# One addition a tile in place, a mean-free W_out, and weight preparation moved between engines

### Which function is being tuned?

```python
xn = (x - mean(x)) / sqrt(var(x) + 1e-5)                 # over the 256 features

# branch 1, on xn
x_inner, z = split(xn @ W_in.T, 2)                       # 512 features each
x_conv = silu(causal_conv4(x_inner) + conv_b)            # one filter a feature, along time
h_t = 0.95 * h_(t-1) + x_conv_t                          # along time
s_C = second half of x_conv @ W_x.T                      # 16 states
y = h * (s_C @ exp(B_log).T) * silu(z)
resid = xn + y @ W_out.T
ln = (resid - mean(resid)) * rsqrt(var(resid) + 1e-5) * ln_g + ln_b

# branch 2, on xn: both operands rounded to a 6-bit grid in blocks of 32
ffn = dequantised(xn) @ dequantised(W_ffn).T + ffn_b

out = x + ln + ffn
```

### Which lines change?

- xn and x now lie side by side in one tile `rows`, in three buffers. One addition on VectorE adds a whole PSUM bank to both, in place.
- W_out has the mean over its output features taken off before it is split, so that y @ W_out has no mean over the features; as xn has none either, resid has none. The sum of rows, its mean and nmr2 are left out, and the variance comes from the squares alone.
- In the second normalisation GpSimd multiplies by ln_g first; then comes the factor rstd2 on ScalarE, and VectorE adds. In the last batch one fused operation a tile on VectorE does the factor and the addition.
- The output is stored from `rows`; the fourth batch of x is loaded in halves, each after the store of that half of batch 0.
- w_in_low goes from VectorE to GpSimd. The work on B, W_x, W_out and the FFN weight stands later in the order.
- The loop over the middle steps is written out.

The diff, cut to its core (semaphores, tile names in unchanged operations, and blank lines are left out):

```diff
+        rows = sb("rows", [P, XS, 2, NT, DM])
         mv = sb("mv", [P, NT, 2])
         bn6 = sb("bn6", [P, NT, 6])
...
-        rstd1 = sb("rstd1", [P, XS, NT])
         nmr1 = sb("nmr1", [P, NT])
-        rstd1_now = sb("rstd1_now", [P, NT])
-        xn = sb("xn", [P, NT, DM])
+        rstd1 = sb("rstd1", [P, NT])
         xd = sb("xd", [P, HT, DM])
         amax = sb("amax", [P, NT * NBLK])
         s64 = sb("s64", [P, NT * NBLK])
...
+        def xn_of(b):
+            return rows[:, b % XS, 0, :, :]
+        def x_of(b):
+            return rows[:, b % XS, 1, :, :]
+        w_in_f = xn_of(1).rearrange("p (k a) n -> p k (a n)", k=KM)
+        w_out_f = xn_of(2)[:, 0:4, :]
+        w_ffn_nat = xn_of(2)[:, 4:6, :]
...
@@ -310,18 +310,11 @@
         def is_last(b):
             return isinstance(b, int) and b == LAST
-        def of_half(op):
...
-            def store(b, g):
-                sp.wait_ge(out_ready, 2 * b + g + 1)
-                sp.dma_start(out[b, half(g), :].rearrange("(t p) d -> p t d", p=P),
...
-            for i, pair in enumerate(PAIRS):
-                if i == 1:
-                    store(LAST, 0)
-                sp.wait_ge(pair_done, i + 1)
-                sp.dma_start(out[LAST, pair.start * P:pair.stop * P, :].rearrange("(t p) d -> p t d", p=P),
...
+            def store(b, i):
+                cols = groups(b)[i]
+                sp.wait_ge(out_ready, group_count(b, i))
+                sp.dma_start(out[b, cols.start * P:cols.stop * P, :].rearrange("(t p) d -> p t d", p=P),
+                             x_of(b)[:, cols, :]).then_inc(stored, 16)
+            for b in range(NB):
+                for i in range(len(groups(b))):
+                    store(b, i)
+                    if b == 0:
+                        sp.wait_ge(stored, 16 * (i + 1))
+                        sp.dma_start(x_of(XS)[:, tiles(i), :], x_tiles(XS, i * HT, HT)).then_inc(x3_loaded[i], 16)
+            sp.wait_ge(stored, 16 * (2 * NB + 1))
...
                 wait(pool, rstd1_ready, n)
-                wait(pool, xn_ready, NT * (b - 1) + HT * (g + 1))
                 wait(pool, nm1_ready, n)
-                pool.tensor_tensor(nmr1[:, cols], nm1[:, cols], rstd1_now[:, cols], ALU.mult).then_inc(nmr1_ready, 1)
-                pool.tensor_copy(rstd1[:, b % XS, cols], rstd1_now[:, cols]).then_inc(rstd1_kept, 1)
+                pool.tensor_tensor(nmr1[:, cols], nm1[:, cols], rstd1[:, cols], ALU.mult).then_inc(nmr1_ready, 1)
             @of_batch
             def conv_tap0(b, c):
...
+            def rstd_2(b, i):
+                cols = groups(b)[i]
+                n = cols.stop - cols.start
+                wait(pool, ve2_ready, group_count(b, i))
+                wait(pool, out_ready, 2 * (b - 1) + min(i, 1) + 1)
+                pool.tensor_tensor(rstd2[:, cols], ve2[:, cols], minus_half[:, 0:n], ALU.pow).then_inc(rstd2_ready, 1)
+            @of_batch
+            def scale_g(b, i):
+                cols = groups(b)[i]
+                n = cols.stop - cols.start
+                wait(pool, sq_done, NT * b + cols.stop)
+                pool.tensor_tensor(xn_of(b)[:, cols, :], xn_of(b)[:, cols, :],
+                                   g_row[:, :].unsqueeze(1).broadcast_to([P, n, DM]), ALU.mult).then_inc(scaled_ready, 1)
...
+            def w_in_low(h):
+                cols = slice(h * DI, (h + 1) * DI)
+                pool.wait_ge(w_in_hi_ready, h + 1)
+                pool.tensor_tensor(w_in_lo[:, :, cols], w_in_f[:, :, cols], w_in_hi[:, :, cols].bitcast(F32),
+                                   ALU.subtract).then_inc(w_in_lo_ready, 1)
+            def centre_w_out():
+                pool.wait_ge(w_out_summed, 1)
+                chain(pool.tensor_scalar(w_out_sum[:, :], w_out_sum[:, :], -1.0 / DM, None, ALU.mult))
+                pool.tensor_tensor(w_out_f, w_out_f, w_out_sum[:, :].unsqueeze(2).broadcast_to([P, NCH, DM]),
+                                   ALU.add).then_inc(w_out_centred, 1)
             def w_out_low():
                 pool.wait_ge(w_out_hi_ready, 1)
                 pool.tensor_tensor(w_out_lo[:, :, :], w_out_f, w_out_hi[:, :, :].bitcast(F32),
                                    ALU.subtract).then_inc(w_out_lo_ready, 1)
-            def prepare_bias():
+            def split_bias():
                 chain(pool.memset(ones_f, 1.0))
                 pool.tensor_copy(ones_r[:, :], ones_f)
@@ -496,6 +479,8 @@
                 chain(pool.tensor_tensor(bias_a, bias_a, bias_b, ALU.add))
                 chain(pool.tensor_copy(bias_hi[:, :], bias_a))
                 chain(pool.tensor_tensor(bias_b, bias_a, bias_hi[:, :].bitcast(F32), ALU.subtract))
+            def place_bias():
                 chain(pool.tensor_scalar(bias_b, bias_b, ident[:, 1:2], None, ALU.mult))
                 chain(pool.tensor_scalar(bias_a, bias_hi[:, :].bitcast(F32), ident[:, 0:1], None, ALU.mult))
                 pool.tensor_tensor(bias_rows[:, :], bias_a, bias_b, ALU.add).then_inc(bias_ready, 1)
@@ -508,11 +493,15 @@
                 gate(here, 2)
                 scale_g(prev, 0)
                 if first(nxt):
...
+                    w_in_low(1)
+                    place_bias()
+                    centre_w_out()
+                dequantise(here, 0)
+                if first(here):
                     w_out_low()
-                dequantise(here, 0)
                 gate(here, 3)
                 dequantise(here, 1)
                 y_low(here, 0)
@@ -528,9 +517,8 @@
                 conv_tap0(nxt, 3)
             every_step(pool, step)
-            rstd_2_pair(0)
-            scale_g_half(LAST, 0)
-            rstd_2_pair(1)
...
             def normalise(b, g):
                 wait(act, nmr1_ready, 2 * b + g + 1)
-                wait(act, rstd1_kept, 2 * b + g + 1)
-                wait(act, tn_ready, 2 * (b - 1) + g + 1)
-                wait(act, xq_ready, 2 * (b - 1) + g + 1)
+                if b == 1:
+                    act.wait_ge(w_in_lo_ready, 2)
+                if b == 2:
+                    act.wait_ge(w_out_lo_ready, 1)
+                    act.wait_ge(wd_t_ready, 1)
+                wait(act, out_ready, 2 * (b - XS) + g + 1)
                 for t in range(g * HT, (g + 1) * HT):
-                    act.activation(xn[:, t, :], x_in[:, b % XS, t, :], ACT.Identity, bias=nmr1[:, t:t + 1],
-                                   scale=rstd1[:, b % XS, t:t + 1]).then_inc(xn_ready, 1)
+                    act.activation(xn_of(b)[:, t, :], x_of(b)[:, t, :], ACT.Identity, bias=nmr1[:, t:t + 1],
+                                   scale=rstd1[:, t:t + 1]).then_inc(xn_ready, 1)
...
+            def squares(b, i):
+                cols = groups(b)[i]
+                for t in range(cols.start, cols.stop):
+                    wait(act, taken, NT * b + t + 1)
+                    if t >= 2:
+                        wait(act, sq_done, NT * b + t - 1)
+                    act.activation(sq_out[:, t % 2, :], xn_of(b)[:, t, :], ACT.Square,
+                                   accum_out=ssq[:, t:t + 1]).then_inc(sq_done, 1)
                 wait(act, sq_done, NT * b + cols.stop)
-                act.activation(ve2[:, cols], ssq[:, cols], ACT.Copy, scale=1.0 / DM ** 3,
+                wait(act, rstd2_ready, 2 * (b - 1) + min(i, 1) + 1)
+                act.activation(ve2[:, cols], ssq[:, cols], ACT.Copy, scale=1.0 / DM,
                                bias=LN_EPS).then_inc(ve2_ready, 1)
...
+            def norm_2(b, i):
+                if b < LAST:
+                    cols = groups(b)[i]
+                    wait(act, scaled_ready, group_count(b, i))
+                    wait(act, rstd2_ready, group_count(b, i))
+                    for t in range(cols.start, cols.stop):
+                        act.activation(xn_of(b)[:, t, :], xn_of(b)[:, t, :], ACT.Copy,
+                                       scale=rstd2[:, t:t + 1]).then_inc(norm_ready, 1)
...
                 normalise(nxt, 1)
                 silu_z(here, 3)
                 xn_high(nxt, 0)
-                if first(nxt):
-                    b_exponential()
-                    mask_b()
                 xn_high(nxt, 1)
                 y_high(here, 0)
-                if first(nxt):
-                    w_ffn_high()
                 y_high(here, 1)
                 xd_high(here, 0)
                 y_high(here, 2)
                 if first(nxt):
                     w_in_high(1)
+                    w_x_high()
+                    b_exponential()
+                    mask_b()
                 y_high(here, 3)
                 xd_high(here, 1)
-                if first(nxt):
-                    w_x_and_out_high()
                 taps(nxt, 0)
                 squares(prev, 1)
                 taps(nxt, 1)
+                taps(nxt, 2)
                 norm_2(prev, 1)
-                taps(nxt, 2)
                 silu_x(nxt, 0)
                 silu_z(nxt, 0)
                 silu_x(nxt, 1)
+                if first(nxt):
+                    w_ffn_high()
```

(123 more changed lines are left out.)

98 lines of the change are left out of this document (22 added, 76 removed).

### Where does the old version spend its time?

The page is one execution under the profiler, slowest core; times in us unless marked ns, Lnnn a source line. Parts: engine busy times, 40 slices in busy tenths (PEclk is TensorE's granted clock), DMA queues, the critical chain, the costliest instruction groups (busy, mean ns, idle before and its releaser), DMA issues.

```text
span 247.7 us, 3799 instructions
## 1 busy us (share of the span) xinstructions
PE 210.5 (85%) x1252; PEld 173.6 (70%) x1252; DVE 208.8 (84%) x335; ACT 159.5 (64%) x258; POOL 178.1 (72%) x127
## 2 busy tenths in 40 slices
PE   0346998395999999999999999999999999479960
PEld 0235786153689896887898968878979678379950
DVE  3998499969869999599999998999999789945355
ACT  2695785386685645957898369678983750872540
POOL 1529567995765499966986899988869996853162
PEclk9999999979799999999999999999999999759995
DMA  7985000000000000000620200010002000200105
GB/s 230 266 258 169 1 0 3 0 1 0 0 3 0 1 3 1 0 3 0 165 91 0 85 0 0 0 67 18 3 0 85 0 3 0 85 0 33 56 0 169
DMA packets 10773, 11.12 MB, mean 45 GB/s; under 512 B 648, under 2 KB 10120, under 8 KB 10760
## 3 DMA queue, kind: packets, MB, share of 16 engines
q1 hardware_dynamic: 9488, 9.96, 12.7%
q10 hardware_dynamic: 1272, 0.99, 1.5%
HBM read 6.76 MB, written 4.19 MB: 44 GB/s over the span
## 4 chain that ended last, share of the span: by engine, by line
PE 43%; POOL 18%; issue 13%; DVE 12%; ACT 7%; DMA 3%; POOLq 1%; SPq 0%; DVEq 0%; ACTq 0%
PE slot L763 7%; PE slot L764 6%; PE slot L765 6%; POOL hy_rows L412 5%; POOL xc L404 4%; DVE xc L1004 4%; PE slot L759 4%; PE obank L857 4%; PE obank L864 4%; PE obank L856 4%; DMA rs<-L_attn_W_in 3%; POOL rs L463 2%; PE obank L763 2%; PE obank L764 2%; PE obank L765 2%
## 5 line engine op out<-in xcount | busy, mean ns | idle before, releaser
L763 PE MATMUL slot<-xn_hi,w_in_lo 128*128 128x512 f32 x128 | 53.6, 419 | 3.3 <-DVE xn_lo L993 2.0
L764 PE MATMUL slot<-xn_lo,w_in_hi 128*128 128x512 f32 x128 | 52.4, 409 | 0.0
L765 PE MATMUL slot<-xn_hi,w_in_hi 128*128 128x512 f32 x128 | 52.2, 408 | 0.0
L404 POOL TENSOR_TENSOR xc<-xc,tap 128x1021 f32<-128x1021 f32 x16 | 39.7, 2481 | 10.8 <-DVE xc L1004 10.5
L412 POOL TENSOR_TENSOR hy_rows<-hy_rows,sz 128x1024 f32<-128x1024 f32 x16 | 33.8, 2111 | 16.9 <-DVE hy_rows L1033 16.9
L1004 DVE SCALAR_TENSOR_TENSOR xc<-slot,cw,xc 128x1023 f32<-128x1023 f32 (+1 forms) x32 | 40.4, 1261 | 5.2 <-ACT tap L630 5.0
L1033 DVE TENSOR_TENSOR_SCAN hy_rows<-decay,xc 128x1024 f32<-128x1024 f32 x16 | 40.1, 2505 | 1.5 <-ACT xc L642 1.5
L763 PEld LDWEIGHTS slot<-xn_hi,w_in_lo 128*128 128x128 f32 x128 | 25.4, 198 | 11.6 <-DVE xn_lo L993 3.0
L857 PE MATMUL obank<-w_out_hi,y_hi 128*128 128x256 f32 x128 | 32.7, 287 | 0.0
L856 PE MATMUL obank<-w_out_lo,y_hi 128*128 128x256 f32 x128 | 32.6, 287 | 0.0
L765 PEld LDWEIGHTS slot<-xn_hi,w_in_hi 128*128 128x128 f32 x128 | 25.2, 197 | 6.2
(11 more groups left out here) (105 smaller groups left out, 496.3 us busy)
## 6 DMA issues: line engine op xcount, KB each, us to landing
y<-fx SPq DMA_DIRECT2D x7, 512.0 KB, 2.9
x_in<-L_attn_x SPq DMA_DIRECT2D x3, 1024.0 KB, 5.9
x_in<-L_attn_x SPq DMA_DIRECT2D x2, 512.0 KB, 4.3
rs<-L_attn_W_in SPq DMA_DIRECT2D x2, 512.0 KB, 9.5
fx<-L_attn_W_out SPq DMA_DIRECT2D x1, 512.0 KB, 12.4
y<-fx SPq DMA_DIRECT2D x2, 256.0 KB, 2.1
fx<-L_ffn_weight ACTq DMA_DIRECT2D x1, 256.0 KB, 5.3
xc<-L_attn_B_log ACTq DMA_DIRECT2D x1, 256.0 KB
```

The lines of the kernel that those rows point to most:

```text
L404: pool.tensor_tensor(xc[:, c, TAPS - 1:], xc[:, c, TAPS - 1:], tap0[:, c % 2, 0:n], ALU.add).then_inc(conv_ready, 1)
L763: pe.matmul(dst, w_lo, m_hi, start=first, stop=False)
L764: pe.matmul(dst, w_hi, m_lo, start=False, stop=False)
L765: return pe.matmul(dst, w_hi, m_hi, start=False, stop=last)
```

### What were the times without the change?

| what | before |
|---|---|
| device time, median of 3 (lowest to highest) | 248.26 us (247.86 to 248.48) |
| the profiled execution: its time; its span | 249.63 us; 247.7 us |
| busy: PE, DVE | 210.5 us, 208.8 us |
| busy: ACT, POOL | 159.5 us, 178.1 us |
| PE busy in 24:36, 36:48, 48:60, 60:72 us | 12.00, 8.11, 9.52, 10.10 us |
| scale_g on POOL, 128x1024 (L463) | x7, mean 2506 ns |
| nmr2 on POOL, 128x4 (L444) | x7, mean 775 ns |
| w_out_low on POOL, 128x1024 (L486) | x1, 2400 ns |
| the read of take's sum, 128x1 on DVE (L1068) | x32, mean 82 ns |
| w_in_low on DVE, 128x1024 (L1089) | x2, mean 1310 ns |

### What was predicted before the run?

The prediction took TensorE to bound the middle, leaving gains only in head and tail: 1.2 + 1.0 + 0.5 = 2.7 us, from 248.3 to 245.6 us, with a range from 242.0 to 249.0 us.

### What happened to the run time?

| what | before | after |
|---|---|---|
| device time, median (lowest to highest) | 248.26 us (247.86 to 248.48) | 260.46 us (258.95 to 260.87) |
| the profiled execution's span | 247.7 us | 259.0 us |
| busy: PE, DVE | 210.5, 208.8 us | 212.7, 203.6 us |
| busy: ACT, POOL | 159.5, 178.1 us | 150.2, 184.1 us |

What follows compares the result with a forecast made beforehand.

Steps and rivals of the forecast that it cites:

- Middle: 0: Middle of the kernel: about 2 us a batch off VectorE and normalise about 3 us later, together saving 0 us.
- rival: norm_2's wait holds transposes 2 us in two or three batches, head's gain lost: 250.5 us; slower by over 0.3%: chance 0.18.
- The delay: Middle: norm_2 waits for GpSimd's scale_g, after rstd_1 and a gate, so normalise comes about 3 us later.
- The slack: Middle: TensorE's transposes have little slack for the later normalise; no size was given.
- TensorE sets the pace in the middle, so work taken from the others is worth little: TensorE is busy in nearly every stretch from 72 to 204 us, so relieving other engines there gains little.
- Head: 1.2 us saved: Start: moving ScalarE's work on B brings the first projection up to 4 us earlier; GpSimd's longer queue leaves 1.2 us.
- The described part: Head: xn_hi's second half and first projection up to 4 us earlier; GpSimd's queue before its first convolution addition about 30 us.
- A tile's addition takes 0.7 us: Middle, VectorE: one addition over 512 columns takes 0.7 us, replacing 0.47 + 0.42 us and a 0.08 us read.
- Tail: 1.0 us before the last matmul and 0.5 us after it: End: no nmr2 and shorter takes save about 1 us; after the last matmul, fewer operations save 0.5 us.

### Why was the prediction wrong?

The prediction was 245.6 us, with a range from 242.0 to 249.0 us; 260.46 us was measured.

**The main cause** is one wait in ScalarE's order. The change lets GpSimd multiply by ln_g first, and ScalarE's second normalisation (`norm_2`) wait for it. GpSimd comes to that multiplication only after two powers and a gate for the next batch. ScalarE stood idle for 5.84 us there in the first full step and for 7.60 us in the second, and the eight tiles of the next batch's first normalisation and a silu of z stood behind it. TensorE, which had been busy without a break, then waited for both. In the two full steps the time from one batch's last transposes to the next's went from 49.5 and 49.4 us to 54.0 and 56.3 us: 11.4 us together. The span grew by 11.3 us, since the 2.15 us that the start lost and the 2.2 us that the end won cancel. With the old order put back for the first half of the batches alone the kernel took 248.14 us. With the new order kept and that one operation moved behind what does not need it, it took 249.0 us. The kernel before, with a similar wait added and nothing else, took 255.84 us instead of 248.7 us in the same runs.

**The step that failed: "Middle: 0".** The prediction named this very mechanism, said that normalise would come about 3 us later and that TensorE's transposes had little slack, and then set the term to zero without a sum; 11.4 us were measured. As its rival it priced it at 2 us in each of two or three batches, and gave 250.5 us; by its own terms (246.8 us without the head's gain, and 4 to 6 us) that is 250.8 to 252.8 us, still far too little. One size was wrong, one was not worked out, and one term was missing. Times within a step are counted from ScalarE's copy of the preceding batch's last transposes.

- The delay. norm_2 began at 99.64 us before and at 107.76 us after; of these 8.1 us 2.15 us were already there at the start of the step, so 6.0 us came in the step, not 3. In the second step it was 8.2 us. The trace of before held this size: in it GpSimd ended the same multiplication 6.5 us after norm_2 had begun in the first full step, and 8.0 us after in the second. A delay of 3 us needs GpSimd to be 3.5 us earlier. It began the multiplication earlier, at 33.0 us into the step (104.33 - 71.31) instead of 34.5 us (103.70 - 69.16), but it took 3.40 instead of 2.40 us, so that it ended only half a microsecond earlier; in the second step it ended 0.1 us later. The nmr2 product that was removed had taken 1.88 us there only because it overlapped a scan of VectorE (elsewhere it took 0.20 us); after, the first power took that place and 2.89 us.
- The slack. It was little, as the prediction said, and it did not cover the delay. In the first full step the silu of z ended 5.6 us later in the step, and TensorE's product behind it came 3.5 us later: 2.1 us were slack. In the second step it ended 7.3 us later, and 1.7 us were slack. The trace of before shows it: norm_2, eight tiles and silu_z(3) lie end to end on ScalarE from 99.64 to 106.57 us, and TensorE came to that product at 108.70 us.
- The clock, for which the prediction had no term. The same matmuls of the two full steps kept TensorE busy 4.0 us longer than before. Behind the first hole, from 116 to 120 us, the mean granted clock was 0.57. In the second TensorE was busy only 0.79 us of the 4 us from 164 us, and from 168 to 172 us the granted clock was 0.50, the lower of its two levels (1.2 GHz). In the chain of waits, the eight transposes at 171.82 us took 1.90 us, and those at 115.10 us, ahead of the first fall, 1.02 us. So a hole in TensorE's work cost more than its length: 7.4 us of the 11.4 us were waiting, 4.0 us the lower clock.

**"TensorE sets the pace in the middle, so work taken from the others is worth little"**: right, and more than I made of it. Without the wait the two full steps took 49.17 and 49.65 us, against 49.46 and 49.42 us before the change. An engine that is busy without a break can only lose, so a new wait on a path to it should have been priced first.

**"Head: 1.2 us saved"**: wrong in sign, the start lost 2.15 us in the two profiled executions. The described part held: the second half of xn_hi began at 16.60 instead of 18.21 us, TensorE's first projection at 18.98 instead of 20.47 us, and GpSimd's first convolution addition, which I had at about 30 us, at 31.54 us instead of 31.09 us, in an execution whose W_in was split 1.23 us later (11.45 against 10.22 us). What I left out is w_out_low's new place: it ran into VectorE's fourth scan and stretched it from 2.28 to 3.72 us. With w_out_low moved behind the gate the scan took 2.28 us and the kernel 258.31 us; together with the old order for the first half it took 246.86 us. The size of the loss is uncertain by about 1 us, as the start differs between executions. The copy of batch 0's last transposes began at 69.16 and 68.05 us in two kernels with the old head, at 68.79 to 71.31 us in four with the new one, and at 67.71 and 68.50 us in the two with w_out_low moved. So without that collision the head gained about 0.5 us, less than that spread.

**"A tile's addition takes 0.7 us"**: right, 0.677 us on average for what took 0.47 + 0.08 + 0.42 us. It bought nothing in the middle, as forecast.

**"Tail: 1.0 us before the last matmul and 0.5 us after it"**: 2.2 us were won, not 1.5 us, and they lay elsewhere. From the copy of batch 2's last transposes to that of batch 3 the time fell by 0.5 us, and from there to the start of the last tile's take by 0.05 us: about 0.6 us before the last matmul. From the start of the last tile's take to the end of the last operation ahead of its store it took 5.94 us before (239.10 to 245.04 us) and takes 4.38 us now (252.06 to 256.44 us): 1.6 us after it. The nmr2 product that fell away there, priced at 0.7 us, had taken 1.28 us, beside an addition on VectorE.

### What carries over to other kernels?

Before an operation on an in-order engine is made to wait for something new, list what stands behind it and who waits for that: here a wait of 6 to 8 us held back work that had nothing to do with it, and moving the operation behind that work gave the loss back. Its length can be read from the trace of before, as the time from where the waiting operation begins to where the awaited one ends (6.5 and 8.0 us here; 6.0 and 8.2 us came). A wait that ends on the path of an engine busy without a break is to be priced at its delay less the measured slack, plus what the lower clock behind a hole costs (4.0 us here beside 7.4 us of waiting); a term with a known mechanism and an unknown size is not zero. Work taken from an engine shortens its queue only where it did not run in the shadow of something else.

### What did the runs show of the hardware?

VectorE's scan and GpSimd's elementwise operations held each other up: whichever began second took about as long as if it had started where the first ended. In the kernel before, GpSimd's power on 128x4 beside a scan:

```profile
48.08 2.36 DVE L1033 TENSOR_TENSOR_SCAN hy_rows<-decay,xc 128x1024 f32<-128x1024 f32 x1
```

```profile
48.25 3.02 POOL L390 TENSOR_TENSOR rstd_now<-ve,minus_half 128x4 f32<-128x4 f32 x1
...
51.85 1.01 POOL L390 TENSOR_TENSOR rstd_now<-ve,minus_half 128x4 f32<-128x4 f32 x1
```

The power that began inside the scan took 3.02 us, the next one 1.01 us, and the first ended 0.8 us after the scan. It held the other way as well, with the scan as the later of the two. In the four kernels in which w_out_low ran just ahead of the fourth scan, the scan took 3.08, 3.72, 3.94 and 4.36 us, and each time it ended 2.15 us or 2.16 us after w_out_low; without it it took 2.28 us. The scan reads two tensors from SBUF. VectorE's quantise, which does too, showed the same in the kernel after: it took 2.90 us where it began at 102.56 us, behind a gate of GpSimd that had begun at 102.38 us and took 2.00 us; and where it came first, at 100.05 us, it took 1.23 us and GpSimd's power, begun at 100.16 us, took 1.99 us. GpSimd's multiplication, begun at 104.33 us within the long quantise, took 3.40 us instead of 2.40 us. The convolution operations, which read one operand from PSUM, took 1.26 us on average in both kernels.

The Trainium skill, GPSIMD Engine Reference, section 1 (Specifications), states that GpSimd's SBUF interfaces are shared with VectorE, with contention for VectorE instructions in a 2-port performance mode or with two SBUF inputs. The traces agree, with 3.72 against 2.28 us for the scan and 3.02 against 1.01 us for the power.

A second point is TensorE's clock. Finer windows of the kernel after (columns as before):

```profile
112.00:116.00 4.00, 2.28 (x19) 1.68 (x18) 0.74 (x1) 3.22 (x5) 1.54 (x1) 1.00 0.02 4
116.00:120.00 4.00, 4.00 (x23) 3.87 (x23) 4.00 (x5) 1.03 (x2) 0.46 (x1) 0.57 0.00 0
...
164.00:168.00 4.00, 0.79 (x7) 0.62 (x6) 2.28 (x2) 4.00 (x9) 3.98 (x2) 0.90 0.00 0
168.00:172.00 4.00, 3.16 (x13) 2.11 (x13) 0.52 (x1) 3.45 (x6) 1.32 (x1) 0.50 0.00 0
```

The granted clock, the column before the last two, fell to 0.57 and to 0.50, each time right behind a stretch in which TensorE had stood idle: for 3.2 us from 108 to 116 us, and for 3.2 us from 164 to 168 us. In the kernel before with only the wait added, TensorE idled 1.7 us from 108 to 112 us and the clock stayed at 1.00; the 313 matmuls of that step kept it busy for 49.23 us, no longer than before. With the old order for the first half it stood at 1.00 from 108 to 120 us and from 156 to 180 us.
